# Gram matmuls of two samples in two column groups, with z written in halves

### Which function is being tuned?

```python
e = stack([tbl_0[ids[:, 0]], ..., tbl_25[ids[:, 25]]], axis=1)        # 2048 x 26 x 128
combined = concatenate([dense[:, None, :], e], axis=1)               # 2048 x 27 x 128
interactions = einsum('bfd,bgd->bfg', combined, combined)            # the Gram of each sample
flat = interactions[:, iu, ju]                                       # 351 pairs above the diagonal
h = concatenate([dense, flat, dense], axis=1)                        # 2048 x 607
h = maximum(h @ W_top1 + b_top1, 0)                                  # 512
h = maximum(h @ W_top2 + b_top2, 0)                                  # 256
y = h @ W_top3                                                       # 1
```

### Which lines change?

The Gram matmul takes two samples at once: 54 columns of `xt` against the same 54. Two column groups of 64 hold two such matmuls side by side. Each result holds four 27x27 blocks, of which the two on the diagonal are wanted; the copies take all, and the z writes pick the diagonal ones. A bank now holds 8 such matmuls a column group, so a half `a` fills and empties four banks' worth (`FILLS`) instead of two. `gram_sb` holds one half `a` instead of both: 32 samples' places of 54 columns instead of 64 of 27. z is written after each half, with four DMAs of half the size each. The order of samples within a turn changes, which the copies of x and y follow.

```diff
-    HALF = QUAD // 2
+    FILL = 8
+    FILLS = QUAD // FILL
+    TWO = 2
+    F2 = TWO * F
...
-        gram_sb = sb("gram_sb", [P, F, QT])
+        gram_sb = sb("gram_sb", [P, F2, QUAD])
...
-        z_dram = nc.dram_tensor("z_dram", (F * F, NJ, QT), F32, kind="Internal").ap()
+        z_dram = nc.dram_tensor("z_dram", (F * F, TWO, PAIR * TWO, QUAD), F32, kind="Internal").ap()
...
             def write_z(i, first):
-
-                sp.wait_ge(gram_copied, (i + 1) * (2 * PAIR))
-                sp.nop(nofuse=True)
                 if not first:
                     for c in range(ZC):
                         sp.wait_ge(z_in[c], i * (DMA * chunk_runs[c]))
                         sp.nop(nofuse=True)
-                for j in range(NJ):
-                    sp.dma_start(z_dram[:, j, :].rearrange("(f g) q -> f g q", g=F),
-                                 gram_sb[j * QUAD:j * QUAD + F, :, :]).then_inc(z_out, DMA)
+                for a in range(PAIR):
+                    sp.wait_ge(gram_copied, i * (PAIR * FILLS) + (a + 1) * FILLS)
+                    sp.nop(nofuse=True)
+                    for j in range(NJ):
+                        t, s = j // TWO, j % TWO
+                        p0 = t * (P // TWO) + s * F
+                        sp.dma_start(z_dram[:, s, a * TWO + t, :].rearrange("(f g) q -> f g q", g=F),
+                                     gram_sb[p0:p0 + F, s * F:(s + 1) * F, :]).then_inc(z_out, DMA)
 
             def read_z(i, first):
-                sp.wait_ge(z_out, (i + 1) * (DMA * NJ))
+                sp.wait_ge(z_out, (i + 1) * (DMA * NJ * PAIR))
...
             def copy_grams(i, a, first):
-                if a == 0 and not first:
-
-                    dve.wait_ge(z_out, i * (DMA * NJ))
-                for b in range(2):
-                    dve.wait_ge(gram_ready, i * (2 * PAIR) + 2 * a + b + 1)
-                    q0 = a * QUAD + b * HALF
-                    dve.tensor_copy(gram_sb[:, :, q0:q0 + HALF],
-                                    gram_ps[:, b, 0:HALF * F].rearrange("p (q g) -> p g q", g=F)
+                if not (first and a == 0):
+
+                    dve.wait_ge(z_out, i * (DMA * NJ * PAIR) + a * (DMA * NJ))
+                for b in range(FILLS):
+                    dve.wait_ge(gram_ready, i * (PAIR * FILLS) + a * FILLS + b + 1)
+                    dve.tensor_copy(gram_sb[:, :, b * FILL:(b + 1) * FILL],
+                                    gram_ps[:, b % 2, 0:FILL * F2].rearrange("p (q g) -> p g q", g=F2)
                                     ).then_inc(gram_copied, 1)
...
-                for b in range(2):
-                    if not (first and a == 0):
-
-                        pe.wait_ge(gram_copied, i * (2 * PAIR) + 2 * a + b - 1)
-                    for q in range(HALF):
-                        for j in range(NJ):
-                            p = j * QUAD + b * HALF + q
-                            mm = pe.matmul(gram_ps[j * QUAD:j * QUAD + F, b, q * F:(q + 1) * F],
-                                           xt[:, a, p, :], xt[:, a, p, :], start=True, stop=True,
-                                           tile_position=(0, j * QUAD))
+                for b in range(FILLS):
+                    if not (first and a == 0 and b < 2):
+
+                        pe.wait_ge(gram_copied, i * (PAIR * FILLS) + a * FILLS + b - 1)
+                    for q in range(FILL):
+                        for j in range(TWO):
+                            p, p0 = TWO * (j * QUAD + b * FILL + q), j * (P // TWO)
+                            both = xt[:, a, p:p + TWO, :].rearrange("d s f -> d (s f)")
+                            mm = pe.matmul(gram_ps[p0:p0 + F2, b % 2, q * F2:(q + 1) * F2],
+                                           both, both, start=True, stop=True, tile_position=(0, p0))
                     mm.then_inc(gram_ready, 1)
```

More of the change, by code:

```diff
@@ L175, in build_dlrm @@
         y_out = sem("y_out")
-        z_dram = nc.dram_tensor("z_dram", (F * F, NJ, QT), F32, kind="Internal").ap()
-        out_v = out.rearrange("(i a j q) o -> i j a (q o)", a=PAIR, j=NJ, q=QUAD)
+        z_dram = nc.dram_tensor("z_dram", (F * F, TWO, PAIR * TWO, QUAD), F32, kind="Internal").ap()
+        out_v = out.rearrange("(i b) o -> i o b", b=COLS)
         ids_v = ids_cols.rearrange("n (i b) -> i n b", b=COLS)
-        xt_dense = xt[:, :, :, 0:1].rearrange("d a (j q) f -> d j a (q f)", j=NJ)
+        xt_dense = xt[:, :, :, 0:1].rearrange("d a (m s) f -> d s (a m f)", s=TWO)
         def by_unit(ap, c):
@@ L266, in store_y @@
                     sp.nop(nofuse=True)
-                sp.dma_start(out_v[bass.ds(i, 1)], y_sb[0:1, :].rearrange("o (j a q) -> o j a q", j=NJ, a=PAIR)
+                sp.dma_start(out_v[bass.ds(i, 1)], y_sb[0:1, :]
                              ).then_inc(y_out, DMA)
@@ L388, in result @@
                     act.wait_ge(y_out, i * DMA)
-                act.copy(y_sb[0:1, :], mlp_ps[0:1, (U - 1) % 2, 0:COLS]).then_inc(mlp_copied, 1)
+                act.copy(y_sb[0:1, :].rearrange("o (m s) -> o s m", s=TWO),
+                         mlp_ps[0:1, (U - 1) % 2, 0:COLS].rearrange("o (s m) -> o s m", s=TWO)
+                         ).then_inc(mlp_copied, 1)
             def pair(i, first, mlp, first_mlp):
@@ L428, in last_result @@
                 act.wait_ge(y_out, i * DMA)
-                act.copy(y_sb[0:1, :], mlp_ps[0:1, 1, 0:COLS]).then_inc(last_copied, 1)
+                act.copy(y_sb[0:1, :].rearrange("o (m s) -> o s m", s=TWO),
+                         mlp_ps[0:1, 1, 0:COLS].rearrange("o (s m) -> o s m", s=TWO)).then_inc(last_copied, 1)
             def split_hi(k):
@@ L494, in copy_x @@
                     dve.wait_ge(x_split, i * 2)
-                dve.tensor_copy(x_sb.rearrange("d (j a q) -> d j a q", j=NJ, a=PAIR), xt_dense
+                dve.tensor_copy(x_sb.rearrange("d (s m) -> d s m", s=TWO), xt_dense
                                 ).then_inc(x_copied, 1)
@@ L572, in _ @@
             for b in range(2):
-                dve.memset(gram_ps[:, b, 0:HALF * F], 0.0).then_inc(gram_cleared, 1)
+                dve.memset(gram_ps[:, b, 0:FILL * F2], 0.0).then_inc(gram_cleared, 1)
             dve.wait_ge(row_ids_ready, 1)
@@ L722, in last_layer2 @@
             def last_layer2(i):
-                pe.wait_ge(gram_copied, TURNS * (2 * PAIR))
+                pe.wait_ge(gram_copied, TURNS * (PAIR * FILLS))
                 for c in range(C1):
```

### What does the profiler show before the change?

The page is one execution under the profiler, slowest core; times in us unless marked ns, Lnnn a source line. Parts: engine busy times, 40 slices in busy tenths (PEclk is TensorE's granted clock), DMA queues, the critical chain, the costliest instruction groups (busy, mean ns, idle before and its releaser), DMA issues.

```text
span 422.7 us, 14777 instructions
## 1 busy us (share of the span) xinstructions
PE 331.7 (78%) x6144; PEld 308.0 (73%) x6144; DVE 242.2 (57%) x702; ACT 179.9 (43%) x255; POOL 266.7 (63%) x279
## 2 busy tenths in 40 slices
PE   0342747589768997999799988996689968997776
PEld 0342647489658995899589967995489958996775
DVE  1234768559588793579357945792447835751221
ACT  2013445237433663366326642662136632663224
POOL 6727711777777777777777777777777577770000
PEclk9955888969967998999889999998869999999899
DMA  4553434747655454356534753466255243420220
GB/s 105 134 124 123 151 106 133 114 109 188 163 117 117 109 106 110 96 116 122 107 86 122 125 113 82 123 126 112 66 135 113 57 102 94 118 54 9 56 53 2
DMA packets 51801, 44.37 MB, mean 105 GB/s; under 512 B 31676, under 2 KB 45532, under 8 KB 51744
## 3 DMA queue, kind: packets, MB, share of 16 engines
q0 software_dynamic: 8704, 17.84, 23.3%
q1 hardware_dynamic: 43040, 25.64, 22.2%
HBM read 37.48 MB, written 5.98 MB: 103 GB/s over the span
## 4 chain that ended last, share of the span: by engine, by line
PE 62%; DMA 13%; issue 10%; SPq 7%; ACT 3%; POOL 2%; DVE 1%; POOLq 0%; ACTq 0%
PE select_ps L614 26%; PE gram_ps L645 14%; DMA stage<-in_tbl 7%; PE turn_ps L630 7%; PE mlp_ps L660 6%; SPq L222 4%; PE mlp_ps L674 4%; POOL rows_sb L335 2%; PE mlp_ps L662 2%; DMA rows_sb<-in_tbl,idx 2%; DMA stage<-in_w 2%; PE mlp_ps L682 2%; ACT xt L366 1%; DMA z_dram<-gram_sb 1%; SPq L232 1%
## 5 line engine op out<-in xcount | busy, mean ns | idle before, releaser
L335 POOL DMA_INDIRECT rows_sb<-in_tbl,idx x272 | 265.9, 978 | 113.1 <-issue 78.6
L614 PE MATMUL select_ps<-onehot,tab_hi 125*128 125x256 f32 x576 | 155.8, 304 | 45.8 <-DVE onehot L475 41.0
L475 DVE TENSOR_SCALAR onehot<-ids_sb,row_ids_f 125x256 fp32r<-125x256 int32 x576 | 176.2, 377 | 13.0 <-PE select_ps L614 8.4
L614 PEld LDWEIGHTS select_ps<-onehot,tab_hi 125*128 125x128 f32 x576 | 118.2, 205 | 48.8 <-issue 47.0
L614 PE MATMUL select_ps<-onehot,tab_lo 125*128 125x256 f32 x576 | 150.9, 296 | 0.0
L614 PEld LDWEIGHTS select_ps<-onehot,tab_lo 125*128 125x128 f32 x576 | 118.5, 206 | 0.0
L366 ACT COPY xt<-turn_ps 128x512 f32<-128x512 f32 (+1 forms) x80 | 92.1, 1174 | 46.4 <-PE turn_ps L630 46.4
L355 ACT COPY xt<-select_ps 128x256 f32<-128x256 f32 x72 | 49.5, 688 | 110.7 <-PE select_ps L614 109.9
L645 PE MATMUL gram_ps<-xt 128*27 128x27 f32 x4096 | 59.8, 202 | 36.6 <-issue 28.2
L645 PEld LDWEIGHTS gram_ps<-xt 128*27 128x27 f32 x4096 | 50.2, 113 | 49.2 <-issue 41.1
L486 DVE COPY gram_sb<-gram_ps 128x432 f32<-128x432 f32 x32 | 19.4, 606 | 85.7 <-PE gram_ps L645 85.5
(11 more groups left out here) (77 smaller groups left out, 247.1 us busy)
## 6 DMA issues: line engine op xcount, KB each, us to landing
ids_sb<-in_ids_cols SPq DMA_DIRECT2D x8, 750.0 KB
z_dram<-gram_sb SPq DMA_DIRECT2D x32, 182.2 KB
stage<-in_tbl SPq DMA_DIRECT2D x9, 500.0 KB
rows_sb<-in_tbl,idx POOLq DMA_INDIRECT x272, 3.6
ids_sb<-in_ids_cols SPq DMA_DIRECT2D x8, 375.0 KB
late<-z_dram SPq DMA_DIRECT2D x24, 104.0 KB
rows_sb<-in_dense SPq DMA_DIRECT2D x16, 64.0 KB
stage<-in_w SPq DMA_DIRECT2D x3, 234.0 KB
```

The lines of the kernel that those rows point to most:

```text
L335: gp.indirect_dma_start(out=rows_sb[:, a, f, :], out_offset=None, in_=gathered_tables[f - 1], in_offset=bass.IndirectOffsetOnAxis(ap=idx[: ...
L475: ins = dve.tensor_scalar(onehot[:, n % PARTS, c, :], ids_sb[:, k, :], row_ids_f[:, h * VH + c:h * VH + c + 1], None, ALU.is_equal)
L614: mm = pe.matmul(select_ps[:, k % 2, 0:COLS], tab[:, k, c0:c0 + D], onehot[:, n % PARTS, c, :], start=(c0 == 0 and tab is tab_hi), stop=(c ...
```

### What were the times without the change?

| | |
|---|---|
| time, median of 3 runs | 430.66 us (423.88 to 431.54) |
| span of the profiled execution | 422.7 us |
| mean granted TensorE clock | 0.903 |
| TensorE matmul busy | 331.7 us (78%), 6144 records |
| TensorE weight load busy | 308.0 us (73%) |
| VectorE busy | 242.2 us (57%) |
| GpSimd busy | 266.7 us (63%) |
| ScalarE busy | 179.9 us (43%) |
| chain that ended last | TensorE 62%, DMA 13%, issue 10% |
| of it, the Gram matmuls | 14% |

### What did the forecast say?

TensorE was taken to bound the kernel. Each turn loses 7.2 us and gains 2, so 5.2; eight turns make 42 us, counted as 37 for partial hiding: 430.7 + 37 = 468 us, between 442 and 486.

### Faster or slower?

The edit cost 5.7% of the run time.

| | before | after |
|---|---|---|
| time, median | 431.1 us (423.88 to 434.02, 4 runs) | 451.85 us (449.72 to 454.03, 4 runs) |
| ratio after / before | | 1.057, 95% interval 1.051 to 1.062 |
| span of the profiled execution | 422.7 us | 451.9 us |
| mean granted TensorE clock | 0.903 | 0.890 |
| mean length of a turn, from the z writes of the second turn to those of the eighth | 44.2 us | 48.0 us |

The kernel became 5.7% slower. Every ratio here leaves disturbed runs out, and so is not the quotient of the medians. The profiled execution of before is the quickest of its four, the one of after the slowest of its four (454.03 us), so the traces lie 29.2 us apart where the medians lie 20.8 us apart. A turn's length is (395.65 - 130.57) / 6 = 44.2 us before and (417.05 - 129.22) / 6 = 48.0 us after, by the first z write of each turn: 3.8 us a turn.

What follows compares the result with a forecast made beforehand.

Steps and rivals of the forecast that it cites:

- The first half gives back 2 us a turn: First Gram half on TensorE: instruction-stream stops should mostly go, work by width stays 3.8 us, giving back about 2 us a turn.
- The second half stops for the landing: Second Gram half: VectorE's evictions wait for the first half's z in memory; stage ends at 224.0 instead of 216.8, 7.2 us lost.
- I take 8 us: Time assumed from the first half's first z write issue to its landing in memory, putting the landing at 221.5.
- A lower clock could add some: TensorE's clock after each stop could be lower and add some time; no size was given.
- 5.2 us a turn, 37 us in all: Net loss: 7.2 us lost, 2 gained a turn; eight turns make 42 us, counted as 37 for the kernel.
- In the first turns, where other loads bound TensorE, part of it hides: First turns: part of the 42 us loss should hide behind other loads, so 37 us was counted.
- The strongest way to the other side: Gram stage: z lands soon after two banks fill, both halves 3.8 us, about 404 us; faster by over 2% had 0.08.

### Why was the prediction right, and where its sum was off?

The main cause of the slower time is a wait that the halved buffer puts in the middle of the Gram stage. The Grams of the second half may not be copied out before the first half's z has landed in memory, and TensorE can fill only two of the half's four banks' worth ahead of those copies. It stopped there 6.38 us in the turn read and 51.0 us in eight turns; with two stops of the same kind behind late copies in the first two turns it makes 57.3. With a separate buffer for the second half, and everything else of the change kept, the kernel took 411.63 us instead of 451.85, and was 4% faster than the kernel before (ratio 0.962, 0.955 to 0.969).

Point by point, the prediction being 468 us, between 442 and 486, and slower with a chance of 0.82, against 451.85 us measured:

- *The first half gives back 2 us a turn, since the matmuls are the same by width and the stops in the instruction stream go.* Right, and 0.5 us more than counted: 5.95 us became 3.46, in one piece, and the 28.2 us of idle put down to issue at these matmuls fell to 0.4. What "issue" is, no row shows. The doubled number of copies was hidden, as said: 0.61 us of copy in some 0.87 us of fill.
- *The second half stops for the landing.* Right in kind; the sum went 1.0 us too high: the stage ends 11.35 us after its begin instead of 5.1, 6.2 us lost, where 7.2 were counted. The step that was mis-sized is the landing: "I take 8 us", and it was 6.41 (222.80 to 229.21). The y store ahead was also quicker, 0.29 us instead of 0.72, and the first write came 1.12 us after TensorE had begun the half, not 1.86.
- *A lower clock could add some.* It did, and was not in the sum: at 0.50 the last two fills took 3.24 us, not the 1.9 counted, and the next select 2.78 us instead of 2.01. With 48 extra matmuls that keep TensorE at work in the stop they went back to 1.81 and 2.02 us, and the kernel took 446.62 us.
- *5.2 us a turn, 37 us in all.* The turn read grew by 4.0 us: -2.5 (first half), -0.5 (transposes and last layer between the halves, now at full clock), +6.2 (second half), +0.8 (first select); the mean turn grew by 3.8. That 5.2 came so near is in part luck: the landing and the place in the queue were counted 2.3 us too long, while 1.3 us of slow fills and 0.8 of slow select were left out. The sum counted 37 us in all; the traces lie 29.2 apart and the medians 20.8. So of the 16 us by which 468 was too high about half is a price too high, and half is the distance between traces and medians.
- *In the first turns, where other loads bound TensorE, part of it hides: 37 us instead of 42.* Wrong: up to the end of the second turn's Grams the kernel lost 11.2 us, more than two later turns (7.5 us). TensorE stopped 8.74 us in the first turn's second half, and in the second turn in both halves: 5.51 us while VectorE was held by a weight load, and 3.72 us for the landing.
- *The strongest way to the other side: both halves at 3.8 us, 404 us.* That is what the separate buffer gives, 3.5 us a half; it took 411.63 us. By its trace another engine then sets the turn, which the prediction did not look at: GpSimd's 34 gathers of a turn, 1.25 us apart, are 42.5 us, and the mean turn was 42.35. The kernel before, at 44.2 us a turn, had by this reading less than 2 us to gain there, not 3.4. The separate buffer also left stops of 8.31, 5.34 and 4.57 us in the first two turns.

Neither part of the change costs this alone. With z in halves and the old one-sample Grams the kernel took 437.38 us (ratio 1.022, 1.012 to 1.032), though VectorE waited 60.4 us for the same landings: two fills a half fit the two banks, so TensorE went on to the next selects and only VectorE stood. Pairing with room for both halves has the ratio 0.962. If the two simply multiplied, together they would make 0.983; measured is 1.057. That is an estimate, since both of these kernels write z in halves. The difference, about 7% or 31 us, is what only the two together cost, and the traces show where: in the wait on TensorE's path and the half clock behind it. And it is the time of landing that counts, not the number of small writes: with the first half's four writes issued 2.7 us earlier the kernel took 435.74 us.

Halving the bytes made the landing little quicker. In the chains that ended last, the piece from the start of a fourth z write to its landing took, before (182 KB) and after (91 KB, two of four turns, which span 3.40 to 3.97 us):

```profile
399.29 4.61 DMA z_dram<-gram_sb
```

```profile
320.88 3.59 DMA z_dram<-gram_sb
...
372.97 3.79 DMA z_dram<-gram_sb
```

The Trainium skill says, in "SBUF — State Buffer", under "The DMA setup-cost knee", that a transfer pays about 2 us whatever its bytes, mostly for completion. These pieces agree in kind, half the bytes taking off a fifth; no run here shows the 2 us by themselves.

### What carries over to other kernels?

When a change lets a buffer hold half as much, look for who must now wait for whom inside the stage, and count how many steps the engine that sets the time can go ahead: with as many banks as fills the wait stayed on the side engine, with twice as many fills it was on the path. Price such a wait from the first issue of the write to the release of the waiter, place in the queue included, and add what runs at half clock behind such a stop. Before paying for a faster stage, look at which engine is busy without a pause beside it; here, by the trace, GpSimd's gathers take over once a turn is 2 us shorter.

### What did the runs show of the hardware?

- FP32 Gram matmuls of 54 columns in two column groups ran at 27 ns a record (3.46 us for 128), against 14.8 ns for 27 columns in four groups. At this size doubling the width at half the number costs nothing, and it ends the stops: the kernel with 4096 Gram records lost 28.2 us to issue at them, the one with 2048 lost 0.4.
- Behind the stop of 6.38 us the granted clock was 0.50, and two fills took 3.24 us that take 1.81 at 1.00. With 48 matmuls in the stop it stayed at full speed; those fills were back at 1.81 us, but the whole kernel gained only 5.2 us by the medians. In the kernel before, such a fall came behind a stop of 1.38 us: 1.00 until 251.35 us, 0.50 from 252.59 to 254.10.
- SyncE took 0.72 us to issue the y store of 256 numbers in pieces of 32, and 0.29 us for the same store as one row.
